# 64-row projections and transposes, the rotary's bias on ScalarE, and a new order of steps in an attention kernel

### Which function is being tuned?

```python
def reference(x, Wqkv, bqkv, Wo, bo, factors, bias):
    xn = _layernorm(x, axis=-1)                       # x: (4, 512, 256)
    qkv = xn @ Wqkv.T + bqkv
    q, k, v = to_heads(qkv)                           # 16 heads of 16
    q, k = _rope(q), _rope(k)                         # q * cos + rotated_half(q) * sin
    att = jnp.einsum('bhqd,bhkd->bhqk', q, k) / 4
    att = jax.nn.softmax(jnp.where(causal, att, -jnp.inf), axis=-1)
    s = (att @ v) @ Wo.T + bo
    mixed = jnp.einsum('btd,rde->bte', xn, factors) / math.sqrt(8) + bias
    return x + s * _silu(mixed)
```

### Which lines change?

- The q/k, value/gate and (but for the last batch) output projections work on two banks at once with 64 rows of the array each: in a first turn the upper 64 rows feed one bank and the lower 64 the other, in a second turn (a step of its own) the sides are swapped.
- Transposes, but for the first batch's x and the last batch's y, take 64 of the input's partitions each and write 64 columns into each of two banks.
- For all units but the first, ScalarE adds the q/k bias while it copies the projection out of PSUM; VectorE multiplies by the cosines and GpSimd by the sines, from SBUF.
- The values' bias leaves GpSimd: it is multiplied by the output weights once on TensorE ("bias_o") and added to the output bias.
- The first half of the factors is loaded ahead of the q/k weights and summed ahead of the first transposes; the two halves have a bank each.
- 20 warm-up products in place of 24, then 2 in place of 5.
- Each engine has an order of steps of its own; banks come from a fixed list, and every pair of maxima lies in two adjacent banks.

```diff
-WARM_UP = 24
-KEEP_WARM = 5
+WARM_UP = 20
+KEEP_WARM = 2
...
+ORDERS = {
+    "tensor": """
+    keep_warm 0 0, sum_factors 0 0, turn_x 0 0-1, begin_qk 0 0, project_qk 0 1, begin_qk 0 2, sum_factors 0 1,
+    project_qk 0 3, begin_vg 0 0, begin_vg 0 2, project_vg 0 1, project_vg 0 3, turn_x 1 0, bias_o 0 0,
+    maxima 0 0 + maxima 0 2, maxima 0 4, begin_vg 1 0, maxima 0 6, project_vg 1 1, maxima 0 8, begin_qk 1 0,
...
+FIRST_BANKS = (
+    "0124630462042604206404620462064026042604620260206420642062402460246024602402460406240642064206420642"
...
+            load_factors(sp, 0)
             raw = wqk.rearrange("(k p) n -> p k n", p=P)
...
-            for k in range(KC):
-                sp.dma_start(fac[:, k], factors[:, k * P:(k + 1) * P, :].rearrange("r p e -> p r e")
-                             ).then_inc(s_fac[k], 16)
+            load_factors(sp, 1)
...
+        def half_products(pe, banks, turn, operands):
+            last = []
+            for n, at in enumerate(operands):
+                last = []
+                for which, (bank, (lhs, rhs, columns)) in enumerate(zip(banks, at)):
+                    rows = side(which + turn)
+                    last.append(pe.matmul(bank[:, columns], lhs[rows], rhs[rows], start=(turn == 0 and n == 0),
+                                          stop=(turn == 1 and n == len(operands) - 1)))
+            return last
...
+        def turn_tiles(pe, banks, tiles, column):
+            for tile, at in zip(tiles, column):
+                for n, bank in enumerate(banks):
+                    mm = pe.transpose(bank[0:math.prod(tile.shape[1:]), at * ROWS:(at + 1) * ROWS], tile[side(n)],
+                                      ident[side(n), side(n)])
+            return mm
...
-                    for n, (k, (a, m)) in enumerate(products):
-                        mm = pe.matmul(ps[:, :], wqk_sb[:, a, k, i * P:(i + 1) * P], xnT[:, m, k, :],
-                                       start=(n == 0), stop=(n == len(products) - 1))
-                    mm.then_inc(done_pe[kind], 1)
+                    first_turn_done(pe, half_products(pe, both_banks(("project_qk", b, i)), 0,
+                                                      qk_operands(b, i, products)), ("project_qk", b, i))
+                elif kind == "project_qk" and i % 2:
+                    pe.wait_ge(s_halves, halved_at[(kind, b, i - 1)])
+                    for mm in half_products(pe, both_banks((kind, b, i - 1)), 1, qk_operands(b, i - 1, products)):
+                        mm.then_inc(done_pe[kind], 1)
...
+                elif kind == "bias_o":
+                    pe.wait_ge(s_last_split, 1)
+                    pe.wait_ge(s_bias_split, 2)
+                    for n, (k, (a, m)) in enumerate(products):
+                        mm = pe.matmul(ps[:, 0:C], bias_v_split[:, a, k, :], wo_sb[:, m, k, :], start=(n == 0),
+                                       stop=(n == len(products) - 1))
...
+                if (b, i) in BY_SCALAR:
...
+                    eng.tensor_tensor(by_sin[:], biased[i], sin_t[:].unsqueeze(1).broadcast_to([P, 2, T]), ALU.mult
+                                      ).then_inc(s_by_sin, 1)
...
+                elif kind == "by_cos":
+                    dve.wait_ge(*qk_taken(b, 2 * i + 1))
+                    dve.tensor_tensor(rotated[i], biased[i], cos_t[:].unsqueeze(1).broadcast_to([P, 2, T]), ALU.mult
+                                      ).then_inc(s_by_cos, 1)
...
+                    act.activation(biased[i // 2][:, i % 2, :], ps[:, :], ACT.Identity, bias=bqk_sb[:, i:i + 1], scale=1.0
+                                   ).then_inc(s_biased, 1)
...
-                    for h in range(2):
-                        heads = slice(h * H // 2, (h + 1) * H // 2)
-                        bias_v = bias_sb[:, 0:C].rearrange("p (h d) -> p h d", h=H)[:, heads]
-                        v = vaug[:, b % 2, :, heads, 0:HD]
-                        last = pool.tensor_tensor(v, v, bias_v.unsqueeze(1).broadcast_to([P, QT, H // 2, HD]), ALU.add)
-                    last.then_inc(s_values, 1)
```

More of the change, by code:

```diff
@@ L206, in plan @@
[L206 to L218, removed]
@@ new lines @@
+FIRST_BANKS = (
+    "0124630462042604206404620462064026042604620260206420642062402460246024602402460406240642064206420642"
+    "6420642624064206240624602402460246064026024602642604240264060462046024620462046026404206420420642046"
+    "24062406240620642064260426046230416023")
+BEGUN = {"project_qk": "begin_qk", "project_vg": "begin_vg", "project_o": "begin_o"}
+BY_SCALAR = tuple((b, u) for b in range(B) for u in range(UNITS) if (b, u) != (0, 0))
+TURNED = ("turn_x", "turn_y")
+ON_TWO_BANKS = ("first_shift", "shift", "turn_o", "end_turn_o")
@@ new lines, in in_halves, with turned_by_side, steps_of @@
+def in_halves(kind, b):
+    return kind in BEGUN and (kind != "project_o" or b < B - 1)
+def turned_by_side(kind, b):
+    return kind in TURNED and (kind, b) not in (("turn_x", 0), ("turn_y", B - 1))
+def steps_of(text):
+    order, joined = [], {}
+    for entry in text.split(","):
+        both = entry.split("+")
+        for word in both:
+            kind, b, numbers = word.split()
+            first, _, last = numbers.partition("-")
+            by = 2 if kind == "maxima" or kind == "scores" and len(both) == 2 else 1
+            order += [(kind, int(b), i) for i in range(int(first), int(last or first) + 1, by)]
+        if len(both) == 2:
+            joined[order[-2]] = order[-1]
+    return order, joined
@@ new lines, with banks_for @@
+RING_KINDS = ("turn_x", "bias_o", "sum_factors", "project_qk", "project_vg", "maxima", "first_shift", "shift",
+              "scores", "values", "turn_o", "turn_y", "project_o", "end_values", "end_turn_o", "end_turn_y")
+PAIRED = ("maxima", "scores")
+def banks_for(step):
+    kind, b, i = step
+    if kind in BEGUN.values():
+        (of,) = (name for name in BEGUN if BEGUN[name] == kind)
+        return [(of, b, n) for n in range(i, i + (2 if in_halves(of, b) else 1))]
+    if kind in ON_TWO_BANKS:
+        return [step, step + (1,)]
+    if turned_by_side(kind, b) or kind in PAIRED:
+        return [(kind, b, i), (kind, b, i + 1)]
+    return [step] if kind in RING_KINDS and kind not in BEGUN and step != ("end_values", B - 1, 2) else []
@@ new lines, in block_kernel @@
+def block_kernel(nc, x, wqk, bqk, wv, wo, factors, bias_rows, cos, sin, bv, out):
+    orders = {engine: steps_of(text)[0] for engine, text in ORDERS.items()}
+    joined = steps_of(ORDERS["tensor"])[1]
+    orders["tensor"] = [step for step in orders["tensor"] if step[0] not in PAIRED or step[2] % 2 == 0]
+    pairs_done = set(joined.values())
+    named = {step for order in orders.values() for step in order}
+    named |= {(kind, b, i + 1) for kind, b, i in orders["tensor"] if kind in PAIRED}
+    nth = {}
+    for step in sorted(named):
+        nth[step] = 1 + sum(other[0] == step[0] for other in nth)
+    projected = sorted(step[1:] for step in named if step[0] == "project_qk")
+    bank_of, before_in_bank, held = {}, {}, {}
+    firsts = iter("".join(FIRST_BANKS))
+    for step in orders["tensor"]:
+        for n, entry in enumerate(banks_for(step)):
+            bank = int(next(firsts)) if n == 0 else bank + 1
+            bank_of[entry], before_in_bank[entry], held[bank] = bank, held.get(bank), entry
@@ L370, in ring_bank, with qk_taken, left_by, wait_bank @@
         def ring_bank(step):
-            return ring_ps[ring_place[step] % BANKS]
-        def wait_bank(pe, step):
-            n = ring_place[step] - BANKS
-            if n >= 0:
-                before = ring_order[n]
-                pe.wait_ge(taken[before[0]], nth[before])
-        def wait_two_banks(pe, step):
-            second = step[:2] + (step[2] + 1,)
-            n, m = ring_place[step] - BANKS, ring_place[second] - BANKS
-            if n < 0 or ring_order[n][0] != ring_order[m][0]:
-                wait_bank(pe, step)
-            wait_bank(pe, second)
+            return ring_ps[bank_of[step]]
+        def qk_taken(b, i):
+            by_scalar = (b, i // 2) in BY_SCALAR
+            before = projected[:projected.index((b, i)) + 1]
+            return (s_biased if by_scalar else taken["project_qk"],
+                    sum(((old_b, old_i // 2) in BY_SCALAR) == by_scalar for old_b, old_i in before))
+        def left_by(entry):
+            kind, b, i = entry[:3]
+            if kind == "project_qk":
+                return qk_taken(b, i)
+            return taken[kind], nth[(kind, b, KC - 1 if turned_by_side(kind, b) else i)]
+        def wait_bank(pe, entry):
+            if before_in_bank[entry]:
+                pe.wait_ge(*left_by(before_in_bank[entry]))
+        def wait_two_banks(pe, step):
+            entries = banks_for((BEGUN.get(step[0], step[0]),) + step[1:])
+            found = [left_by(before_in_bank[entry]) for entry in entries if before_in_bank[entry]]
+            if len(found) == 2 and found[0][0] is found[1][0]:
```

(107 more changed lines are left out.)

411 lines of the change are left out of this document (224 added, 187 removed).

### Where does the old version spend its time?

How to read it: one execution, slowest core, us unless ns; L and a number is a source line. 1 busy time by engine, 2 the same in 40 slices (tenths; PEclk the granted TensorE clock), 3 DMA queues, 4 the chain that set the end, 5 groups by cost and what they waited for, 6 DMA issues and landing times.

```text
span 221.5 us, 5568 instructions
## 1 busy us (share of the span) xinstructions
PE 209.9 (95%) x2193; PEld 141.4 (64%) x2193; DVE 165.8 (75%) x271; ACT 137.1 (62%) x268; POOL 112.8 (51%) x104
## 2 busy tenths in 40 slices
PE   6999998988999999999999999999999999999992
PEld 2478866656657556676875576658757565585571
DVE  7469659969999896976995779769965996832053
ACT  2242280295766584985447996992269568969940
POOL 7783969793480610450679500442770029249902
PEclk9999999999999999999999999999999999999997
DMA  5995815216100440161045400026145000002002
GB/s 174 350 357 187 191 65 198 73 57 202 37 0 9 154 133 1 37 205 53 4 143 186 156 3 6 3 76 205 60 153 182 0 9 3 3 9 95 3 0 95
DMA packets 15789, 21.46 MB, mean 97 GB/s; under 512 B 2068, under 2 KB 9236, under 8 KB 15764
## 3 DMA queue, kind: packets, MB, share of 16 engines
q1 hardware_dynamic: 15248, 20.06, 27.4%
q0 software_dynamic: 192, 0.52, 1.0%
q10 hardware_dynamic: 324, 0.52, 0.7%
HBM read 6.16 MB, written 2.10 MB: 37 GB/s over the span
## 4 chain that ended last, share of the span: by engine, by line
PE 70%; DVE 19%; POOL 3%; issue 3%; ACT 2%; DMA 1%; ACTq 0%; DVEq 0%; POOLq 0%
PE ring_ps L482 15%; DVE rowmax L830 12%; PE ring_ps L548 10%; PE ring_ps L519 9%; PE ring_ps L605 8%; PE ring_ps L624 6%; PE ring_ps L492 5%; PE ring_ps L500 5%; PE ring_ps L568 4%; PE ring_ps L674 3%; PE ring_ps L640 2%; DVE rowmax L837 2%; PE ring_ps L679 1%; DMA stack_k<-parts 1%; DVE by_sin L805 1%
## 5 line engine op out<-in xcount | busy, mean ns | idle before, releaser
L830 DVE TENSOR_REDUCE rowmax<-ring_ps 128x2 f32<-128x768 f32 (+3 forms) x100 | 85.7, 906 | 16.2 <-PE ring_ps L500 15.8
L942 ACT ACTIVATE probs<-ring_ps 128x512 f32<-128x512 f32 x160 | 83.6, 611 | 22.3 <-PE ring_ps L500 11.1
L519 PE MATMUL ring_ps<-stack_k,stack_q 62*128 62x512 f32 (+3 forms) x256 | 37.0, 354 | 2.6 <-DVE rowmax L830 1.5
L482 PE MATMUL ring_ps<-probs,vaug 128*17 128x256 f32 (+3 forms) x528 | 37.8, 426 | 0.0
L548 PE MATMUL ring_ps<-stack_q,stack_k 64*128 64x128 f32 (+3 forms) x256 | 36.3, 353 | 0.8 <-DVE rowmax L830 0.4
L500 PE MATMUL ring_ps<-ident_bf,masks 64*128 64x128 bf16 (+1 forms) x640 | 36.4, 210 | 0.0
L712 POOL TENSOR_TENSOR parts<-parts 128x1024 fp32r<-128x1024 f32 x7 | 16.7, 2382 | 26.8 <-ACT parts L913 26.8
L519 PEld LDWEIGHTS ring_ps<-stack_k,stack_q 62*128 62x128 f32 x256 | 20.9, 186 | 12.1 <-issue 5.5
L482 PEld LDWEIGHTS ring_ps<-probs,vaug 128*17 128x17 f32 x528 | 13.9, 97 | 20.8 <-issue 15.8
L548 PEld LDWEIGHTS ring_ps<-stack_q,stack_k 64*128 64x128 f32 x256 | 20.7, 186 | 8.1 <-issue 5.7
L624 PE MATMUL ring_ps<-wvg_sb,xnT 128*128 128x512 f32 x96 | 25.1, 405 | 0.0
(11 more groups left out here) (95 smaller groups left out, 279.3 us busy)
## 6 DMA issues: line engine op xcount, KB each, us to landing
stack_q<-parts SPq DMA_DIRECT2D x48, 128.0 KB, 2.6
stack_k<-parts SPq DMA_DIRECT2D x42, 128.0 KB, 2.6
probs<-factors SPq DMA_DIRECT2D x2, 1024.0 KB, 9.0
out<-result SPq DMA_DIRECT2D x8, 256.0 KB, 2.1
xbuf<-x SPq DMA_DIRECT2D x3, 512.0 KB, 8.3
xbuf<-x SPq DMA_DIRECT2D x2, 256.0 KB, 2.9
probs<-wqk SPq DMA_DIRECT2D x2, 256.0 KB, 4.4
stack_k<-parts POOLq DMA_DIRECT2D x4, 128.0 KB, 3.6
```

The costliest lines, as they stand in the source:

```text
L482: mm = pe.matmul(ps[32 * s:32 * s + HD + 1, first:end], vaug[:, b % 2, j, h, :], probs[:, slot, col + first - j * P:col + end - j * P], st ...
L519: pe.matmul(ps[:, col:col + (tile + 1) * P], qk[b % 2][0][rows, h // SIDES, tile * P:(tile + 1) * P], qk[b % 2][1][rows, h // SIDES, 0:(ti ...
L830: taking = dve.tensor_reduce(of_both, keys, AX_X, ALU.max)
L942: act.activation(probs[:, chunk % PROB_SLOTS, :], ps[:, :], ACT.Exp, scale=float(HD) ** -0.5).then_inc(taken[kind], 1)
```

### How long did it take before?

| | |
|---|---|
| time, median of 3 | 223.49 us |
| profiled execution: its span | 221.5 us |
| TensorE busy | 209.9 us (95%), 2193 products |
| VectorE busy | 165.8 us (75%) |
| ScalarE busy | 137.1 us (62%) |
| GpSimd busy | 112.8 us (51%) |
| chain that ended last | TensorE 70%, VectorE 19% |
| TensorE's granted clock | full in 39 of 40 slices |

### What was expected?

The prediction took TensorE as the bound and summed 223.5 - 1.5 (start) - 3 (projections) - 6 (transposes) - 1 (VectorE's waits) + 1 (value bias) = 213 us, range 206 to 220.

### What happened to the run time?

Slower: a run takes 2.0% more time than it did.

The changed kernel took 227.74 us (median of 4 runs, 225.78 to 229.07) against 222.73 us (221.63 to 223.69) for the kernel before on the same chip: a ratio of 1.0201, 95% interval 1.0151 to 1.0251. It is slower by 5 us, where 213 us was forecast. A ratio leaves out runs more than 1.5% above the fastest of the same kernel, while a median in us is of all its runs.

A forecast was written before the change was run, and what follows sets the result against it.

The forecast's parts named there:

- the first one: Whole kernel: TensorE, busy 209.9 of 221.5 us, bounds it; time falls only as its stream shortens, other engines feeding it.
- TensorE's own work: TensorE's stream: start 1.5 us, projections 3 us and transposes 6 us less, value bias about 1 us more.
- the sum: Whole kernel: 223.5 - 1.5 - 3 - 6 - 1 + 1 = 213 us.
- That term: Projections as 64-row halves: part of 0.39 us per block goes, about 0.12 us for some 25 blocks, 3 us.
- The transposes of the heads' outputs: 60 TensorE records taking 9.7 us, 0.16 each: a quarter of each, 0.04 us, was to go.
- All groups of transposes: About 150 TensorE records become pairs of half the columns, 0.04 us saved on each: 6 us.
- The start: Factor sums replace warm-up products, up to 3.5 us less there; with the rotary chain's limit, 1.5 us counted.
- VectorE's relief: Rotary on VectorE: fourteen pairs go, seven products of about 1.2 us come, some 12 us less; waits worth about 1 us.
- The rival named for the other side: GpSimd's 2.4 us product stretches rotary chains; TensorE waits some 2 us in six units: 225 us; slower given 0.10.

### Why was the prediction wrong?

The main cause of the measured outcome: the change moves the rotary's cosine and sine products for seven of eight units to SBUF, on VectorE and GpSimd at the same time. Where these two products overlap, one of the engines stands still. Seven cosine products took 14.1 us (2.01 us each, the longest 3.26 us) where the shortest took 1.20 us. With GpSimd's product replaced by memsets of about the same length they took 1.25 us each, and the time went from 227.7 to 224.4 us in the medians. The ratio to the kernel before went from 1.0201 to 0.9976 (0.9947 to 1.0006); the medians of all runs on both sides give 1.0047 in place of the latter. So 3.3 to 5 us, most or all of the loss, lie there. The Trainium skill, on the page "SBUF — State Buffer", section "Who interferes with whom", says that a VectorE instruction with two SBUF inputs contends with a GpSimd instruction that reads SBUF and not with one that only writes it; by that rule the products must overlap badly and the memsets must not, and both traces agree. That page calls the shared pair of ports an exclusive lock; the trace agrees, as a cosine product begun at 87.67 us ended 1.1 us after the sine product that had begun at 87.46 us and ended at 89.85 us.

The step that failed is the first one: "TensorE bounds the kernel: it is busy 209.9 of 221.5 us ... so the time can only fall by as much as TensorE's own stream gets shorter", and with it that what it is shortened by is gained. The condition that went with it, that the other engines keep feeding it, was given no price, and it is what did not hold. With a third of the projection products left out of the kernel before, about 17 us of TensorE's work, its busy time fell by 11.6 us and the time by 1.3% (ratio 0.9866, 0.979 to 0.9943), 2 to 3 us. A TensorE that is busy for 95% of the span was no bound on it. Its idle time rose from 11.6 to 20.4 us: its waits for the stacked k went from 0.4 to 3.3 us, and those of its products for the maxima for banks that VectorE had still to read from 1.5 to 3.0 us. So it was in the changed kernel, where TensorE was busy for 9.9 us less and its idle time rose from 11.6 to 26.0 us. Without the stalls of VectorE and GpSimd the changed kernel comes back to about the time of the kernel before, and not to 213 us: that is what this step cost the forecast.

Point by point:

- TensorE's own work was forecast at about 10 us less and measured 9.9 us less, but that sum is in part luck, since the terms were off. With the projections as full-array products in the same order TensorE was busy for 205.9 us instead of 200.0 us; 1.0 us of this lay in warm-up products that were the same in both, so the 64-row products save about 4.9 us, where 3 us stood in the sum. The time was 228.4 against 227.7 us. That term was built on 0.39 us that each block was said to cost besides its products. But 24 products in 5.77 us are four blocks and 12 in 3.08 us two, and both hold the 0.39 us once, so it was the price of an uninterrupted stretch of products. The Trainium skill, on the page "TensorE: Matmul & The Clock Gate", part "Packing small matmuls — row/col tiling", states that a weight load overlaps running products only when its row group differs. The trace of the kernel before differs from this: 24 full-array products, each with a weight load of 0.188 us, took 5.77 us, 0.24 us apiece, so these loads overlapped running products too. Where the 64-row products save their time, no run isolates.
- The transposes of the heads' outputs fell from 9.7 to 7.3 us, 0.04 us for each of 60 records, the size taken. All groups of transposes added up fell from 25.6 to 17.9 us, where 6 us stood in the sum.
- The start was forecast 1.5 us earlier and the first maxima came 2.0 us later. The next batch's transposes and the value bias (1.8 us together) stand ahead of them. With the start put back as it was, the first maxima came at 34.8 instead of 33.1 us and the time was 231.3 us (ratio 1.0288, 1.0208 to 1.0367), which is not clear of the changed kernel's own; what the start costs or gives is not shown.
- VectorE's relief was forecast as 12 us. The fourteen pairs did go, 20.8 us, but the cosine products came at 14.1 us and not at 8.4 us, the division by the sum is two instructions now, and a first normalisation of 0.73 us took 2.2 us beside GpSimd's memsets: VectorE's busy time fell by 1.6 us only. The largest part of the miss is that 1.2 us was taken as if GpSimd were silent.
- The rival named for the other side had the right engines and time (GpSimd's 2.4 us product, a longer rotary chain, 225 us), with another mechanism: not the product's length, which the memsets kept, but that it and VectorE's product stop each other. It was given one chance in ten.
- Undoing single parts was worse than the change. With the bias and both products back on VectorE, in the new orders, the kernel took 242.5 us; with the order of before for the new pieces, 261.6 us. So neither the orders nor the ScalarE bias can be taken back alone; what each is worth by itself is not shown. When GpSimd was made to wait for VectorE's cosines, these took 1.31 us each, but the rotations ended 0.2 to 2.6 us later and the kernel took 231.1 us (ratio 1.036).

What stays open: which chain of VectorE, ScalarE and the stack's transfers sets the remaining 223 us of both kernels, as no run took work away from VectorE's maxima or ScalarE's exponentials. And no run with the whole computation was rid of the stalls without paying for it elsewhere, so the 3.3 to 5 us rest on the kernel with memsets, which leaves the sine part out.

### What carries over to other kernels?

A TensorE that is 95% busy in an in-order stream is not shown to be the bound; leave a tenth of its work out and time that before counting on a saving. Price a VectorE product with both operands in SBUF by what GpSimd does at the same moment. In the kernel before, where one operand came from PSUM, all 32 rotary products of VectorE took 0.73 to 0.75 us, also those that fell into a GpSimd product (0.74 us at 24.41 us, inside one from 24.15 to 25.46 us). Where orders are fitted to the pieces, single parts cannot be undone to find their worth; take one cost away at its place instead.

### What did the runs show of the hardware?

VectorE's 128x1024 product of two SBUF operands took 1.20 us alone and up to 3.26 us beside a GpSimd product of 2.39 us; beside GpSimd memsets it took 1.21 us. GpSimd can be held in the same way: its sine product took 2.38 us undisturbed, but 3.69 us beside a cosine product of 1.20 us begun at 47.04 us, and 3.17 us beside one of 1.41 us begun at 93.25 us. The recorded starts do not always tell which engine is held: at 47 us GpSimd's record begins first and GpSimd waits, at 87 us it begins first and VectorE waits. Memsets are not harmless to every VectorE instruction: two steps of the first normalisation, with one large SBUF input, took 0.73 us together while GpSimd was idle in the kernel before, and 2.20 us beside its memsets in the changed one.

In one stretch of the changed kernel TensorE's granted clock fell to the lower of its two levels (1.2 of 2.4 GHz) after a time of little work. The busy times by stretch show it:

```profile
138.00:142.00 4.00, 4.00 (x58) 2.19 (x57) 4.00 (x4) 2.48 (x5) 2.38 (x1) 1.00 0.00 0
142.00:146.00 4.00, 2.54 (x40) 1.89 (x40) 4.00 (x5) 1.84 (x4) 2.49 (x2) 0.98 0.00 0
146.00:150.00 4.00, 4.00 (x38) 3.01 (x36) 2.38 (x5) 2.17 (x4) 2.38 (x1) 0.59 0.30 99
150.00:154.00 4.00, 3.52 (x54) 3.15 (x52) 3.30 (x5) 2.91 (x6) 1.73 (x1) 1.00 0.49 165
```

The columns after each stretch and its length are TensorE, its weight loads, VectorE, ScalarE and GpSimd, then the granted clock. TensorE was busy for 2.54 of 4 us, and the clock of the next 4 us was 0.59 in the mean; in steps of 1 us it was 0.50 from 146 to 149 us, after a stretch from 143 to 144 us in which TensorE was busy for 0.13 us. This wait, too, began behind a cosine product, of 3.14 us. The clock can thus take back a part of what less work on TensorE saves: in the profiled executions its mean was 0.994 in the kernel before, 0.989 in the changed one and 0.963 in the changed one with a third of its projection products left out.
